# Cross-attention: the sums of a unit's exponentials multiplied directly ahead of the next unit's first values, quotients at the end of the slot

**Profiler page.** How to read it: one execution, slowest core, us unless ns; L and a number is a source line. 1 busy time by engine, 2 the same in 40 slices (tenths; PEclk the granted TensorE clock), 3 DMA queues, 4 the chain that set the end, 5 groups by cost and what they waited for, 6 DMA issues and landing times. The chain is left out here.

```text
span 3555.2 us, 57869 instructions
## 1 busy us (share of the span) xinstructions
PE 3155.0 (89%) x17440; PEld 2310.9 (65%) x17440; DVE 2411.4 (68%) x4449; ACT 1938.0 (55%) x4484; POOL 1310.6 (37%) x1170
## 2 busy tenths in 40 slices
PE   6999999879589999999999999999978999980699
PEld 4777777657456666666666666666646887770587
DVE  7888888657456667666666766666756656776753
ACT  4777777635345555445555545555533335767763
POOL 3333333323345555555555555555532110000000
PEclk9999999989789999999999999999988999995899
DMA  1111111123311121111111112111014456879674
GB/s 64 38 37 32 31 31 31 32 98 131 112 46 49 37 53 44 44 48 49 51 36 49 46 42 50 48 51 38 23 44 136 141 176 204 278 267 374 229 258 150
DMA packets 285235, 328.74 MB, mean 92 GB/s; under 512 B 137648, under 2 KB 162224, under 8 KB 284336
## 3 DMA queue, kind: packets, MB, share of 16 engines
q1 hardware_dynamic: 280208, 306.24, 28.1%
q0 software_dynamic: 4896, 20.97, 1.5%
HBM read 213.88 MB, written 113.25 MB: 92 GB/s over the span
## 5 line engine op out<-in xcount | busy, mean ns | idle before, releaser
L1636 POOL TENSOR_TENSOR b_summed<-b_summed,b_expo 125x448 f32<-125x448 f32 x512 | 615.6, 1202 | 351.4 <-ACT b_expo L1412 327.3
L1516 DVE TENSOR_REDUCE b_neg_max<-b_max 112x1 fp32r<-112x750 f32 x512 | 480.7, 939 | 384.1 <-PE b_max L1303 380.4
L1412 ACT ACTIVATE b_expo<-b_score 125x448 f32<-125x448 f32 x768 | 405.5, 542 | 505.6 <-PE b_score L1323 494.2
L1337 PE MATMUL b_pv<-b_expo,b_v 125*64 125x224 f32 x3072 | 346.9, 361 | 0.0
L1303 PE MATMUL b_max<-b_k_split,b_q_twice 128*112 128x512 f32 (+1 forms) x1024 | 299.3, 374 | 42.3 <-DVE b_neg_max L1516 40.8
L1323 PE MATMUL b_score<-b_q_twice,b_k_split 128*125 128x448 f32 x768 | 298.6, 389 | 35.5 <-ACT b_expo L1412 35.1
L711 POOL TENSOR_TENSOR a_prob<-a_prob,a_inv_total 112x448 f32<-112x448 f32 (+1 forms) x128 | 164.8, 1309 | 348.2 <-DVE a_inv_total L637 348.2
L1323 PE MATMUL b_score<-b_q_max,b_k_max 128*125 128x448 f32 x768 | 281.0, 366 | 0.0
L1337 PEld LDWEIGHTS b_pv<-b_expo,b_v 125*64 125x64 f32 x3072 | 197.9, 136 | 114.4 <-issue 61.2
L1303 PEld LDWEIGHTS b_max<-b_k_split,b_q_twice 128*112 128x112 f32 x1024 | 146.4, 176 | 182.5 <-DVE b_neg_max L1516 112.8
L75 PE MATMUL d_prod<-f_wd_high,f_d_ot_high 128*128 128x512 f32 x336 | 132.8, 395 | 126.0 <-DVE f_d_ot_low L2336 126.0
(11 more groups left out here) (304 smaller groups left out, 8494.1 us busy)
## 6 DMA issues: line engine op xcount, KB each, us to landing
b_q<-qn SPq DMA_DIRECT2D x512, 56.0 KB, 2.0
b_craw<-in_ctx_t_dram SPq DMA_DIRECT2D x96, 250.0 KB, 2.7
gate<-f_g_out SPq DMA_DIRECT2D x84, 256.0 KB, 2.1
f_g_in<-gate SPq DMA_DIRECT2D x42, 512.0 KB, 3.9
up<-f_g_out SPq DMA_DIRECT2D x72, 256.0 KB, 2.3
f_o_u<-up SPq DMA_DIRECT2D x36, 512.0 KB, 8.7
f_d_p<-gated SPq DMA_DIRECT2D x72, 256.0 KB, 4.3
f_d_u<-up SPq DMA_DIRECT2D x72, 256.0 KB, 4.5
```

What stands on the lines that cost most here:

```text
L1337: m = pe.matmul(pv_bank[u % 2][h * XD:(h + 1) * XD, 0:SEQ], v[:, t, j, :], expo[place(u, t)][:, h * SEQ:(h + 1) * SEQ], start=t == 0, stop ...
L1412: act.activation(expo[place(u, t)][:, :], score_bank[t % 2][0:CW, 0:2 * SEQ], ACT.Exp).then_inc(exp_done, 1)
L1516: dve.tensor_reduce(neg_max[:, s:s + 1], max_bank[0:TQ, 0:CTX], AX.X, ALU.max, negate=True).then_inc(max_done, 1)
L1636: pool.tensor_tensor(summed[u % 2][:, :], first_[:, :], second[:, :], ALU.add).then_inc(summed_done, 1)
```

**Starting point.**

| what | value |
|---|---|
| median of three runs | 3553.93 us |
| the profiled execution, its own time | 3556.92 us |
| its span | 3555.2 us |
| TensorE busy, whole span | 3155.0 us (89%) |
| VectorE / ScalarE / GpSimd busy | 68% / 55% / 37% |
| granted TensorE clock, 2000 to 2300 us | 1.00 |
| TensorE busy, 2000 to 2300 us (inside the cross-attention) | 283.30 of 300 us |
| VectorE / ScalarE / GpSimd busy there | 203.73 / 154.52 / 169.00 us |
| sums (`z0`): four matmuls together, one slot | 0.60 us |
| first values (`w0` to `w2`): twelve matmuls together | 1.36 us |
| reciprocals (`n0` on ScalarE): Ln, Exp | 0.36, 0.39 us |
| quotients (`n0` on VectorE): three operations | 0.38, 0.39, 0.40 us |

**Task.**

```python
def _L0_xattn_ref(inputs, latent, wq, wk, wv, wo, q_norm_w, k_norm_w):
    # 16 query heads, 4 key/value heads, 64 wide; 224 queries, 750 context tokens, batch 16
    q = rmsnorm((latent @ wq.T).reshape(B, S_q, H, D), q_norm_w)
    k = rmsnorm((inputs @ wk.T).reshape(B, S_kv, HK, D), k_norm_w)
    v = (inputs @ wv.T).reshape(B, S_kv, HK, D)
    ...
    scores = jnp.einsum('bkgqd,bksd->bkgqs', q, k)
    attn = jax.nn.softmax(scores.astype(jnp.float32), axis=-1).astype(q.dtype)
    out = jnp.einsum('bkgqs,bksd->bkgqd', attn, v)
    ...
    return out @ wo.T
```

**Modification.**

`z0` and `n0` are moved in the lists. On TensorE `z0` moves from between `s3` and `m3` to between the piece `p4` and `w0`. On ScalarE `n0` moves from ahead of the exponentials of `s4` to behind all of the slot's exponentials and `p4`. On VectorE `n0` moves from ahead of `p3` and `p4` to behind them. Nothing else changes.

```diff
-        ORDER = ("m0 a5 s0 l0 p0 p6 s1 m1 w3 w4 w5 a1 p1 p7 m2 s2 p2 s3 a2 z0 m3 n0 s4 a3 p3 s5 a4 x "
-                 "p4 w0 w1 w2 p5").split()
-        DVE_ORDER = "m0 l0 m1 p0 p6 m2 p1 m3 p2 p7 x n0 p3 p4 p5".split()
+        ORDER = ("m0 a5 s0 l0 p0 p6 s1 m1 w3 w4 w5 a1 p1 p7 m2 s2 p2 s3 a2 m3 s4 a3 p3 s5 a4 x p4 "
+                 "z0 w0 w1 w2 n0 p5").split()
+        DVE_ORDER = "m0 l0 m1 p0 p6 m2 p1 m3 p2 p7 x p3 p4 n0 p5".split()
```

**After the run.** Slower: a run takes 1.3% more time than it did.

The changed kernel takes 3599.7 us (median of four runs, 3597.43 to 3603.13), against 3554.8 us for the kernel before: a ratio of 1.0127, 95% interval 1.0115 to 1.014, or 45 us slower. The work is the same, with 57869 instructions in both traces.

The account below looks back on a forecast made before the run. TensorE was taken to bound the stage, busy 283 of 300 us; 13 us for moving `z0` plus 32 us for the chain made 45 us slower, taken as 32: 3586 us, range 3535 to 3622 us.

Parts of the forecast that it names:

- The sums cost 0.6 us in the middle of a slot and 0.4 us beside the values: TensorE: between last score matmul and rough scores the sums add about 0.6 us; beside the fp32 values about 0.4 us.
- up to 0.2 us in each of 128 slots: TensorE, moving the sums from mid-slot to beside the values: a gain of 28 us, much of it given back.
- In four of eight slots the third maximum lets only 0.25 us through, and in the two slots that turn keys a wait for an exponential takes all: Mid-slot on TensorE: `m3` only 0.25 us sooner; a 0.92 us exponential wait takes the rest; 13 us slower in all.
- After a slot that ends with a projection, ScalarE's context copy holds the chain up, and m1 waits 1.2 us more: Slot end: context copy until 2048.88, quotients near 2050.5, maximum near 2051.4; next rough scores wait about 1.2 us.
- Slots that end by turning queries lose 0 to 0.9 us, the others 0.1: Slot ends, late chain's cost by kind of slot: about 2 us per batch entry, 32 us in all.
- Sum 45 us, taken as 32 because some of it should hide: Whole kernel: 13 + 32 = 45 us slower, cut to 32 since earlier exponentials and pieces should hide some.
- 13 us for the place of `z0`, 32 us for the chain: Two terms of the loss: moved sums about 0.8 us per batch entry, late Ln, Exp, quotients and maximum about 2 us.
- The strongest way to the other side: Chain hides behind `w0` to `w2` and next slot's work; 0.2 us per slot gained, about 3528 us; chance faster 0.23.

**Why the prediction was right in direction and range, and where its steps missed.**

The change made the kernel 45 us slower (3599.7 against 3554.8 us); 3586 us was forecast, 32 us slower, with a range of 3535 to 3622 us. In the names used here, a slot is the work on one unit (two query heads), eight to a batch entry; `s0` to `s5` are TensorE's scores, `m0` to `m3` its rough scores for the next unit, of which each waits for VectorE's maximum of the one before; `x` spreads the maxima; "s1 to m1" is the time between the starts of two of them. `z0` are the sums, `n0` the reciprocals (Ln and Exp on ScalarE) and quotients (three operations on VectorE).

**The main cause is the late `n0`: VectorE's three quotient operations now stand directly ahead of the first maximum of the next slot, and TensorE waits for that maximum.** With the late `n0` alone, `z0` in its old place, the kernel took 3640.47 us, 85 us more than before. With the full change but the quotients moved behind that maximum (and with them the split that reads them, which was not moved alone) it took 3546.77 us, 9 us less than before. Of the 85 us, moving only VectorE's quotients behind the two pieces of side work accounts for 39 (3594.25 us), of which about 14 are the two key operations (VectorE's scaling of the next keys) behind the last maximum, which then ran longer (2.32 us instead of 1.46, once per batch entry); the other 46 come when ScalarE's Ln and Exp also go behind its exponentials and copies. Moving `z0` late then takes 41 us off again, for a sum of 45.

Point by point:

- *The sums cost 0.6 us in the middle of a slot and 0.4 us beside the values.* Right. In the slots of unit 5, where nothing fills the gap, s3 to m3 shrank by 0.62 us (s3 to x by 0.71 us); x to the next `m0` grew by 0.39 us. The gain of "up to 0.2 us in each of 128 slots" is 26 us and not the 28 put down. The Trainium skill, TensorE: Matmul & The Clock Gate, section Back-to-back issue gap, puts the gap of an isolated matmul with N columns at N/2.4 + 2.5 ns at the full clock, and that of a stream of weight loads and matmuls, as here, at about 81 ns for 128 columns and 131 ns for 512. The first gives 96 ns for these 224 columns, an estimated 0.38 us for the four records of the sums. The trace has 0.39 us for the four, 98 ns for one, which agrees with either.
- *In four of eight slots the third maximum lets only 0.25 us through, and in the two slots that turn keys a wait for an exponential takes all.* Right: s3 to x shrank by 0.24 to 0.27 us in units 1, 2, 4 and 7 and by 0.01 in units 0 and 6. Missed was unit 3, whose stretch did not shrink either (5.83 to 5.84 us): there the wait moved to the fifth block of scores, from m3 to s4 1.01 to 1.64 us. The place of `z0` so costs 0.18 us a slot by the intervals (0.21 gained, 0.39 paid), 23 us, where 13 were forecast. Part of this is the forecast's own sum: four slots at 0.15 us and two at 0.4 us lost, two at 0.2 us gained make 1.0 us per batch entry, 16 us, and not 0.8.
- *After a slot that ends with a projection, ScalarE's context copy holds the chain up, and m1 waits 1.2 us more.* Right in kind: s1 to m1 grew by 0.92 us, besides the 0.39 us by which `m0` itself came later. The forecast counted from the old time of `m1` and so took in those 0.39 us, which it had already paid for with `z0`. Its own terms (the copy until 2048.88, then 0.75 and 1.2 us) also put the end of the quotients at 2050.83 and not 2050.5, which makes 1.4 us; less the 0.39 that is 1.0, close to the 0.92 measured.
- *Slots that end by turning queries lose 0 to 0.9 us, the others 0.1.* Mis-sized both ways. The others lost most: s1 to m1 grew by 0.58 and 0.60 us in the slots of units 2 and 3, behind those of units 1 and 2, since Ln had to queue behind the last exponential. Behind the slots that turn queries, units 7 and 0 lost 0.22 us and 0.11 us (0.63 less 0.52 won between s0 and s1), and units 5 and 6 gained 0.21 and 0.54 us. The gains are `m0` coming 0.38 us later, while the maximum, counted from x, came only 0.16 us later in unit 5 and 0.17 us sooner in unit 6. There the two key operations ahead of it took 1.27 instead of 1.46 us; with extra matmuls put back in the middle of the slot they took 2.33 us, and s1 to m1 rose from 1.14 to 2.20 us. The sum of the chain was 1.68 us per batch entry, where 2 us were forecast.
- *Sum 45 us, taken as 32 because some of it should hide.* This is the step that failed: the discount had no row behind it, and 45 us were measured. That the terms themselves added up to just that number is in part luck. The place of `z0` was put at 13 us and measured 23, the chain at 32 and measured 27, and within the chain 1.18 us of loss in units 2 and 3, where 0.1 us each was expected, outweighed 0.75 us of gain in units 5 and 6.
- *13 us for the place of `z0`, 32 us for the chain.* The two terms are not independent, and the runs show it. With the late quotients in place, moving `z0` late gains 41 us (3640.47 to 3599.7): in most slots `m1` waits for the maximum anyway, so that `m0` may come 0.39 us later for nothing, the middle gives back 0.21 us a slot, and in unit 6 the key operations take 1.27 us instead of 2.33, which is another 17 us. With the quotients behind the maximum, the same move gains nothing (3542.43 against 3546.77 us, intervals overlapping): by the traces it loses 13 us in the slots of seven units and wins 12 in those of unit 6, again with the key operations. A split of 45 us into a share for `z0` and a share for `n0` depends on which is moved first.
- *The strongest way to the other side: the chain hides, and 0.2 us a slot comes through, 3528 us.* It did not: even with the chain out of the way, the late `z0` was not faster than the old place. What it saves in the middle is mostly waited for there. Extra matmuls of 0.6 us put back between `s3` and `m3` lengthened the stretch s3 to x by only 0.21 us a slot, though they cost 43 us in all, since they brought the longer key operations back too.

The Trainium skill, Trainium Architecture — The Big Picture, section Inside one NeuronCore, says that each engine has its own instruction stream and that they synchronise only through semaphores. The traces agree and show the price: VectorE stood idle for 4.15 us until the reciprocals came, and the maximum, which started 0.63 us behind `m0` in the kernel before, came 1.57 us behind it, when the quotients were done.

**What to carry to other kernels.**

When an engine walks a fixed list, look at what stands directly ahead of the operation that the busiest engine waits for: a piece that ends a long chain (here sums, Ln, Exp, quotients) belongs behind that operation, or so early that its inputs are long there, even if the engine is only two thirds busy. Work that fills a wait costs little where it stands and its full time where it is moved to, so price a move by what TensorE would wait for in the gap that is left. Add up the terms slot by slot, do not discount the sum without a row, and do not expect two moves in one chain to have separate prices. Compare the durations of the same operations in both traces as well as the waits: here a third of one experiment's loss was an operation that ran longer.

**What the runs showed of the hardware.**

The key operations of VectorE (two inputs in SBUF) took longer in some orders, though they are the same. Duration of one, min/median/max in ns, from 1000 to 2500 us, in the kernel before:

```profile
L1493 DVE TENSOR_TENSOR b_kn<-b_kv,b_k_root x84: 676/686/878, 1072.6 to 2426.2; 125x512 f32<-125x512 f32 x84
```

and with the quotients late alone:

```profile
L1493 DVE TENSOR_TENSOR b_kn<-b_kv,b_k_root x84: 678/711/1623, 1075.3 to 2458.7; 125x512 f32<-125x512 f32 x84
```

The operation of 1.62 us, once per batch entry, lies beside an addition of the exponentials on GpSimd; in the kernel before it was a GpSimd addition that stretched, from about 1.15 to 3.13 us, while two key operations of 0.68 us ran. The Trainium skill, SBUF — State Buffer, section SBUF: two separate sides, says that VectorE operations with two SBUF inputs and GpSimd operations that read SBUF share a pair of ports, which whichever starts first takes for its whole instruction, while the other blocks. The traces agree in that one of the two stretches while the other runs; no run here takes one of them away to prove it. That the first keeps the ports for its whole instruction they do not bear out: in the changed kernel the addition had started 0.43 us ahead of the key operations, and yet these ran at 0.67 us each and the addition took 2.70 us (GpSimd's times in a profile are rough). A change of order on VectorE can so change the duration of its operations.

TensorE's weight loads also stood for 0.25 to 0.4 us with no releaser in the profile where the sums or the values (fp32) met scores, rough scores or a projection (fp32r): ahead of the rough scores 53.7 us in 162 times from 1200 to 2600 us before. With `z0` beside the values, which saves one pair of such meetings in a slot, it was 34.8 us in 104 times. Where scores met the turning of queries, fp32 as well, they stood for about 0.02 us, so the type alone does not make it. The matmuls overlap most of this idle time: `z0` took 0.6 us among scores and 0.39 us beside the values, and the 0.2 us between them is what the new place saves. Which property of the groups causes it was not tried.
